# Splitting expert tokens into value and remainder before the scatter instead of per tile

## The diff under test

Normalising for the experts (g_normal) now applies weight and bias on VectorE, with two scalar_tensor_tensor passes in place of one tensor_scalar pass, and a new cell g_split makes the rounded value (VectorE) and the remainder (GpSimd) of all 512 tokens of a run. The scatter moves rows of 2 x 128 values; the tile read brings both parts; a tile takes four transposes and one ScalarE copy into t_parts, which the matmuls read. x_split is gone. The gathered results y_g have one buffer in place of two, so a run's gathers wait for the combination of the run before. The planned moments change too: scatters are 0.0175 apart instead of 0.0115, and at a group's start the last value product (pv) of the group before, its eviction (keep) and turn_out come after the first scores. The buffers of sorted rows are twice as large and are zeroed at the start by 12 transfers instead of 4.

```diff
@@ when_attention
-            if kt:
+            if step:
                 out.append((here + (1 - BURST) / TT / 8 + 0.005, ("pv", n, step - 1)))
-            elif t:
-                out += [(at + 0.02, ("pv", n, step - 1)), (here + 0.005, ("keep", n, t - 1)),
-                        (here + 0.035, ("turn_out", n, t - 1))]
+            if kt == 1 and t:
+                out += [(here + 0.005, ("keep", n, t - 1)), (here + 0.035, ("turn_out", n, t - 1))]
@@ when_routing
-             ("g_pick", 0.215), ("g_weigh", 0.245))
+             ("g_split", 0.205), ("g_pick", 0.22), ("g_weigh", 0.245))
@@ when_experts
-    out += [(b + 1.305 + 0.0115 * i, ("scatter", m, i)) for i in range(4 * TT)]
+    out += [(b + 1.305 + 0.0175 * i, ("scatter", m, i)) for i in range(4 * TT)]
...
-        out.append((at - 0.05 + 0.03 * odd, ("x_split", m, s)))
@@ build
-        tn = sb("tn", [P, 2, TT, C])
+        tn = sb("tn", [P, TT, C])
+        parts = sb("parts", [P, 2, TT, 2, C], F32R)
+        ln2_w = sb("ln2_w", [P, C])
+        ln2_b = sb("ln2_b", [P, C])
...
-        xg = sb("xg", [P, 2, HALVES, C])
-        tT_s = sb("tT_s", [P, 2, TILE])
-        t_hi = sb("t_hi", [P, 2, TILE], F32R)
-        t_lo = sb("t_lo", [P, 2, TILE], F32R)
+        xg = sb("xg", [P, 2, HALVES, 2, C])
+        t_parts = sb("t_parts", [P, 2, 2, TILE], F32R)
...
-        y_g = sb("y_g", [P, 2, 2, TT, C])
+        y_g = sb("y_g", [P, 2, TT, C])
...
-        xs = [nc.dram_tensor(f"xs{i}", (ROWS, C), F32).ap() for i in range(2)]
+        xs = [nc.dram_tensor(f"xs{i}", (ROWS, 2 * C), F32).ap() for i in range(2)]
@@ tensor_program: x_turn, hidden
-                for h in range(HALVES):
-                    last = pe.transpose(dst[:, P * h:P * (h + 1)], xg[:, tile % 2, h, :], ident[:])
+                for part in range(2):
+                    for h in range(HALVES):
+                        at = TILE * part + P * h
+                        last = pe.transpose(dst[:, at:at + P], xg[:, tile % 2, h, part, :], ident[:])
...
-                    pe.wait_ge(x_lo, tile + 1)
+                    pe.wait_ge(act_freed, act_ring.count("x_turn", m, s))
...
-                    pe.matmul(cols, hi, t_hi[:, tile % 2, :], start=True, stop=False)
-                    pe.matmul(cols, hi, t_lo[:, tile % 2, :], start=False, stop=False)
-                    last = pe.matmul(cols, lo, t_hi[:, tile % 2, :], start=False, stop=True)
+                    pe.matmul(cols, hi, t_parts[:, tile % 2, 0, :], start=True, stop=False)
+                    pe.matmul(cols, hi, t_parts[:, tile % 2, 1, :], start=False, stop=False)
+                    last = pe.matmul(cols, lo, t_parts[:, tile % 2, 0, :], start=False, stop=True)
@@ scalar_program: g_turn, x_turn
-                act.activation(tT, filled("g_turn", r)[:], ACT.Identity,
-                               bias=ln_wb[:, 3:4], scale=ln_wb[:, 2:3]).then_inc(act_freed, 1)
+                act.copy(tT, filled("g_turn", r)[:]).then_inc(act_freed, 1)
...
-                src = filled("x_turn", m, s)[:, 0:TILE]
-                if tile >= 2:
-                    act.wait_ge(x_lo, tile - 1)
-                act.activation(tT_s[:, tile % 2, :], src, ACT.Identity,
-                               bias=ln_wb[:, 3:4], scale=ln_wb[:, 2:3]).then_inc(act_freed, 1)
+                act.copy(t_parts[:, tile % 2, :, :].rearrange("p a t -> p (a t)"),
+                         filled("x_turn", m, s)[:]).then_inc(act_freed, 1)
@@ vector_program: g_normal, g_split, x_split
             def g_normal(r):
+                if r:
+                    dve.wait_ge(g_lo, r)
+                dve.wait_ge(g_root, r + 1)
+                for t in range(TT):
+                    last = dve.scalar_tensor_tensor(tn[:, t, :], z[:, r % 2, t, :], m_mv[:, t, 0:1], ln2_w[:],
+                                                    ALU.subtract, ALU.mult)
+                link(last)
+                for t in range(TT):
+                    last = dve.scalar_tensor_tensor(tn[:, t, :], tn[:, t, :], m_small[:, 2, t:t + 1], ln2_b[:],
+                                                    ALU.mult, ALU.add)
+                last.then_inc(g_normed, 1)
+
+            def g_split(r):
                 if r >= 2:
                     dve.wait_ge(xs_done, 16 * 4 * TT * (r // 2))
-                dve.wait_ge(g_root, r + 1)
-                normal(tn[:, r % 2], z[:, r % 2], m_mv, m_small[:, 2, :]).then_inc(g_normed, 1)
+                dve.wait_ge(g_normed, r + 1)
+                dve.tensor_copy(parts[:, r % 2, :, 0, :], tn[:]).then_inc(g_hi, 1)
...
-            def x_split(m, s):
-                tile = TILES * m + s
-                dve.wait_ge(act_freed, act_ring.count("x_turn", m, s))
-                if tile >= 2:
-                    before = tile - 2
-                    dve.wait_ge(act_filled, act_ring.count("hid", before // TILES, before % TILES, 1))
-                dve.tensor_copy(t_hi[:, tile % 2, :], tT_s[:, tile % 2, :]).then_inc(x_hi, 1)
...
-                dve.wait_ge(y_in[r % 2], 16 * 2 * TT * (r // 2 + 1))
+                dve.wait_ge(y_in, 16 * 2 * TT * (r + 1))
@@ pool_program: g_split, scatter, x_split, y_get
+            def g_split(r):
+                pool.wait_ge(g_hi, r + 1)
+                pool.tensor_tensor(parts[:, r % 2, :, 1, :], tn[:], parts[:, r % 2, :, 0, :].bitcast(F32),
+                                   ALU.subtract).then_inc(g_lo, 1)
...
-                                        tn[:, j // TT, j % TT, :], None).then_inc(xs_done, 16)
+                                        parts[:, j // TT, j % TT].rearrange("p a c -> p (a c)").bitcast(F32),
+                                        None).then_inc(xs_done, 16)
...
-            def x_split(m, s):
-                tile = TILES * m + s
-                pool.wait_ge(x_hi, tile + 1)
-                pool.tensor_tensor(t_lo[:, tile % 2, :], tT_s[:, tile % 2, :], t_hi[:, tile % 2, :].bitcast(F32),
-                                   ALU.subtract).then_inc(x_lo, 1)
...
-                    if r >= 2:
-                        pool.wait_ge(combined, r - 1)
+                    if r:
+                        pool.wait_ge(combined, r)
@@ sync_program: weights
-                        halves = dram.rearrange("(p h r) c -> p h (r c)", p=P, h=2)
-                        for h in range(2):
-                            sp.dma_start(halves[:, h, :], zeros[:, 0:ROWS * C // P // 2]).then_inc(zeroed, 16)
+                        pieces = dram.rearrange("(p h r) c -> p h (r c)", p=P, h=6)
+                        for h in range(6):
+                            sp.dma_start(pieces[:, h, :], zeros[:, 0:ROWS * 2 * C // P // 6]).then_inc(zeroed, 16)
```

More of the change, by code:

```diff
@@ L211, in when_experts @@
             out += [(at - 0.25, ("w_load", m, s)), (at - 0.16, ("x_load", m, s)), (at - 0.09, ("x_turn", m, s)),
-                    (at - 0.085, ("x_split", m, s)), (at, ("hid", m, s, 0)), (at + 0.02, ("hid", m, s, 1)),
+                    (at, ("hid", m, s, 0)), (at + 0.02, ("hid", m, s, 1)),
                     (at + 0.13, ("out", m, s, 0)), (at + 0.14, ("out", m, s, 1)), (at + 0.145, ("y_store", m, s))]
@@ L277, in build @@
         w_o = sb("w_o", [P, P])
-        ln_wb = sb("ln_wb", [P, 4])
+        ln_wb = sb("ln_wb", [P, 2])
         w_gate = sb("w_gate", [P, NE])
@@ L428, in build @@
         xg_in = [sem(f"xg_in{i}") for i in range(2)]
-        x_hi, x_lo = sem("x_hi"), sem("x_lo")
+        g_hi, g_lo = sem("g_hi"), sem("g_lo")
         y_kept = sem("y_kept")
         y_out = [sem(f"y_out{i}") for i in range(2)]
-        y_in, combined = [sem(f"y_in{i}") for i in range(2)], sem("combined")
+        y_in, combined = sem("y_in"), sem("combined")
         def retentions(n):
@@ L476, in _ @@
                 load(w_o[:], a["L0_ffn_w_o"])
-                for i, n in enumerate(("ln1_w", "ln1_b", "ln2_w", "ln2_b")):
+                for i, n in enumerate(("ln1_w", "ln1_b")):
                     load(ln_wb[:, i:i + 1], a["L0_ffn_" + n].rearrange("(p o) -> p o", o=1))
+                load(ln2_w[:], a["L0_ffn_ln2_w"].partition_broadcast(P))
+                load(ln2_b[:], a["L0_ffn_ln2_b"].partition_broadcast(P))
                 load(w_gate[:], a["L0_ffn_w_gate"])
@@ L750, in g_turn @@
                 pe.wait_ge(g_normed, r + 1)
-                transposes(for_act("g_turn", r), tn[:, r % 2]).then_inc(act_filled, 1)
+                transposes(for_act("g_turn", r), tn).then_inc(act_filled, 1)
             def g_logits(r):
@@ L1175, in turn_out @@
             def turn_out(n, t):
+                if NG * n + t:
+                    before = NG * n + t - 1
+                    dve.wait_ge(dve_freed, dve_ring.count("turn_out", before // NG, before % NG))
                 src = filled("turn_out", n, t)[:, 0:T].rearrange("p (q g r) -> p q g r", q=TT, g=G)
@@ L1275, in combine @@
                         at = TT * (r % 2) + tt
-                        last = dve.scalar_tensor_tensor(xs_r[:, tt, :], y_g[:, r % 2, k, tt, :],
```

(26 more changed lines are left out.)

## The computation

```python
def layer_norm(x, w, b, eps=1e-05):
    mu = jnp.mean(x, axis=-1, keepdims=True)
    var = jnp.mean(jnp.square(x - mu), axis=-1, keepdims=True)
    return (x - mu) * lax.rsqrt(var + eps) * w + b

def moe_ff(x, w_gate, w1, b1, w2, b2):
    t = x.reshape(B * T, D)
    probs = jax.nn.softmax(t @ w_gate, axis=-1)
    tw, ti = lax.top_k(probs, TOP_K)              # 2 of 8 experts
    tw = tw / jnp.sum(tw, axis=-1, keepdims=True)
    out = jnp.zeros_like(t)
    for e in range(N_EXPERTS):
        we = jnp.sum(jnp.where(ti == e, tw, 0.0), axis=-1)
        h = jax.nn.gelu(t @ w1[e] + b1[e]) @ w2[e] + b2[e]     # 128 -> 512 -> 128
        out = out + we[:, None] * h
    return out

h = x + attention(layer_norm(x, ln1_w, ln1_b), w_qkv, b_qkv, w_o, b_o)
return h + moe_ff(layer_norm(h, ln2_w, ln2_b), w_gate, w1, b1, w2, b2)
```

## The kernel as it stood

| | before |
|---|---|
| median of 3 runs | 4234.1 us (4221.93 to 4238.85) |
| profiled execution's own time | 4231.93 us |
| its span in the trace | 4230.0 us |
| mean granted TensorE clock | 0.89 of full speed |
| TensorE matmul busy | 3548.1 us (84%) |
| VectorE busy | 2629.6 us (62%) |
| ScalarE busy | 2569.8 us (61%) |
| GpSimd busy | 1719.1 us (41%) |
| chain that ended last | PE 62%, DVE 18%, ACT 8%, issue 6%, POOL 4% |

### Its profile

How to read it: one execution, slowest core, us unless ns; L and a number is a source line. 1 busy time by engine, 2 the same in 40 slices (tenths; PEclk the granted TensorE clock), 3 DMA queues, 4 the chain that set the end, 5 groups by cost and what they waited for, 6 DMA issues and landing times.

```text
span 4230.0 us, 66480 instructions
## 1 busy us (share of the span) xinstructions
PE 3548.1 (84%) x24880; PEld 2248.4 (53%) x24880; DVE 2629.6 (62%) x5650; ACT 2569.8 (61%) x4979; POOL 1719.1 (41%) x2148
## 2 busy tenths in 40 slices
PE   4888998888878889898998989898898888888865
PEld 2444565545545455565555656555565545455545
DVE  4666656666766666756667676656766767676521
ACT  1444666666657566665766666666666666666743
POOL 1112225253453534435353343524435353544445
PEclk8778999989889899898999989999898888888877
DMA  5000222222222222222222222222222222222335
GB/s 166 1 1 21 71 75 80 74 74 78 68 79 77 82 81 76 80 74 78 87 78 87 65 85 78 83 84 67 86 67 86 76 83 77 74 84 72 104 109 156
DMA packets 213796, 330.34 MB, mean 78 GB/s; under 512 B 23912, under 2 KB 170472, under 8 KB 213352
## 3 DMA queue, kind: packets, MB, share of 16 engines
q0 software_dynamic: 50944, 238.57, 17.2%
q1 hardware_dynamic: 162536, 87.53, 7.2%
HBM read 265.46 MB, written 63.19 MB: 78 GB/s over the span
## 4 chain that ended last, share of the span: by engine, by line
PE 62%; DVE 18%; ACT 8%; issue 6%; POOL 4%; DMA 1%; POOLq 0%; DVEq 0%; SPq 0%; ACTq 0%
PE bank L729 12%; PE bank L798 9%; PE bank L717 9%; DVE neg_max L1171 7%; PE bank L786 4%; PE bank L575 3%; PE bank L788 3%; PE bank L787 3%; ACT L873 2%; ACT probs L873 2%; PE bank L576 2%; PE bank L545 2%; PE two L697 2%; DVE tn L949 2%; PE two L641 1%
## 5 line engine op out<-in xcount | busy, mean ns | idle before, releaser
L1171 DVE TENSOR_REDUCE neg_max<-two 128x2 fp32r<-128x1024 f32 x1024 | 1249.0, 1223 | 942.2 <-PE two L697 933.7
L873 ACT ACTIVATE probs<-bank 128x512 f32<-128x512 f32 x2048 | 1112.8, 600 | 334.2 <-PE bank L717 328.8
L717 PE MATMUL bank<-Qs,Km 32*128 32x512 f32 x2048 | 659.0, 540 | 73.9 <-ACT probs L873 50.5
L798 PE MATMUL bank<-w_rows,hid 128*128 128x128 f32 x3840 | 618.2, 312 | 62.9 <-ACT probs L873 30.6
L798 PEld LDWEIGHTS bank<-w_rows,hid 128*128 128x128 f32 x3840 | 551.3, 219 | 175.9 <-ACT probs L873 69.7
L697 PE MATMUL two<-Km,Qs 32*128 32x512 f32 x2048 | 565.1, 546 | 75.0 <-DVE neg_max L1171 72.2
L729 PE MATMUL bank<-probs,val 128*32 128x512 f32 x4096 | 616.6, 677 | 0.0
L905 ACT ACTIVATE hid<-bank,w_rows 128x256 f32<-128x256 f32 x960 | 389.5, 475 | 243.0 <-PE bank L788 239.4
L1401 POOL TENSOR_TENSOR t_lo<-tT_s,t_hi 128x256 fp32r<-128x256 f32 x240 | 193.8, 807 | 804.3 <-DVE t_hi L1267 803.8
L717 PEld LDWEIGHTS bank<-Qs,Km 32*128 32x128 f32 x2048 | 257.1, 198 | 404.6 <-ACT probs L873 210.2
L786 PE MATMUL bank<-t_hi,w_rows 128*128 128x256 f32 x960 | 308.2, 321 | 145.6 <-issue 145.1
(11 more groups left out here) (260 smaller groups left out, 5815.2 us busy)
## 6 DMA issues: line engine op xcount, KB each, us to landing
xg<-xs SPq DMA_DIRECT2D x240, 128.0 KB
ys<-y_sb SPq DMA_DIRECT2D x240, 128.0 KB, 1.8
x<-in_x SPq DMA_DIRECT2D x16, 256.0 KB, 3.2
xs<-tn,row_of POOLq DMA_INDIRECT x256, 2.2
y_g<-ys,row_of POOLq DMA_INDIRECT x256, 2.5
out<-x SPq DMA_DIRECT2D x16, 256.0 KB, 2.5
xs<-x SPq DMA_DIRECT2D x4, 960.0 KB, 14.2
w_rows<-all_w,w_row_of POOLq DMA_INDIRECT x240, 5.2
```

Of the source, the lines that this page charges most:

```text
L717: pe.matmul(for_act("s", n, step, g)[:], Km[rows, t % 2, P * kt:P * (kt + 1)], Qs[rows, t % 2, :], start=True, stop=True).then_inc(act_fil ...
L798: last = pe.matmul(dst[:, 0:P], hid[:, tile % 2, c, P * h:P * (h + 1)], w2, start=(c == 0), stop=(c == HC - 1))
L873: act.activation(probs[:, step % 2, g, :], filled("s", n, step, g)[:], ACT.Exp, scale=SCALE).then_inc(act_freed, 1)
L1171: dve.tensor_reduce(neg_max[:, t % 2, qt, cols], filled("max", n, t, qt, half)[:].rearrange("p (g k) -> p g k", g=2), AX_X, ALU.max, negat ...
```

## Forecast, written ahead of the run

The prediction took TensorE's in-order queue to bound this stage. Its terms, 54 - 87 - 20 - 25 + 15 = -63 us, led from 4234 to about 4170 us; it predicted 4165 us, range 4080 to 4240.

## On the chip

The changed kernel takes 4063.83 us (median of 4 runs, 4059.92 to 4067.86) against 4236.07 us before on the same chip: a ratio of 0.96, 95% interval 0.9575 to 0.9624. That is faster by 172 us, where 69 us were forecast.

The account below looks back on a forecast made before the run.

Parts of the forecast that it names:

- the new place of the value product: Behind the next group's first scores, the value product fills part of the 50.5 us that scores wait for exponentials: -25 us.
- Tiles waiting behind GpSimd: Before a tile's first hidden-layer matmul, TensorE waits 145.1 us for t_lo, queued behind DMA issues; about 60% comes back: -87 us.
- 54 - 87 - 20 + 15: In us: added transposes +54, shorter tile waits -87, normalising and casts -20, zeroing and one gather buffer +15.
- Added transposes: On TensorE, four transposes per tile instead of two, 240 x 0.22 us, all on the path: +54 us.
- Normalising: On VectorE, the step ahead of a transpose becomes two passes and a cast, 240 casts go elsewhere: -20 us together.
- Start and end: Doubled zeroing of the sorted rows at the start, and one gather buffer instead of two: +15 us.
- The way to the other side: Tiles wait instead for later scatters or for gathers held by the combination: about 4300 us; slower had chance 0.13.

## Afterwards

### Why the prediction was wrong

**The main cause.** The change made the kernel 172 us faster, 4063.8 us instead of 4236.1 us, and most of that is TensorE's clock, kept up by the new order at the start of a group of heads (the last value product of the group before, its eviction and turn_out now behind the first scores). At the start of a group of heads TensorE runs short of work while ScalarE changes from the GELU to the exponential (table load 1.28 us). Before, the clock fell from 2.4 to 1.2 GHz 3 to 11 us behind 71 of 96 such starts; eight matmuls that take 1.16 us otherwise took 2.08. In the changed kernel it falls behind 28. Between the first and the last value product the time at 1.2 GHz went from 802 to 488 us. TensorE was busy for 730 us of the 802 and 434 us of the 488. If work takes 1.8 (2.08 against 1.16 us) to 2 times as long there, 130 to 148 us of the difference are what the slower clock had cost; this is an estimate. Without the added transposes, TensorE's busy time between the first and the last value product fell by 199 us; what the remaining 50 to 70 us are is not shown.

**What shows that it is the clock.** With the new order alone the kernel took 4149.7 us, 88 us less, although TensorE idled 30 us longer; with only the eviction and turn_out moved it took 4203.1 us, 29 us less, so the 88 us are not the value product's alone. And the kernel before, with the value product left where it was and four useless matmuls of about 1 us put into the dip, took 4183.1 us, 49 us less than without them; with eight useless transposes there instead, 4161.9 us. TensorE's idle time stayed (537 and 547 us against 535); the time at 1.2 GHz fell from 802 to 485 and 454 us. And of the falls behind the starts, those that came behind the place of the added work fell from 56 to 9 and 7, while those ahead of it, which the work can't prevent, did not (15 before, 28 and 27 with it).

**The step that failed.** The prediction gave the new place of the value product 25 us, as work to fill the 50.5 us that scores wait for exponentials. Those waits stayed: 49.8 us after the change. The new order was worth 88 us by itself and 123 us on top of the rest of the change, the split of the tokens ahead of the scatter (4186.5 us with the split alone, 4063.8 us with both). The sum had no term for the clock at all: idle time was counted once, by its length, and the slower matmuls behind it not. That put the result 101 us under the forecast of 4165 us and 16 us under the range.

**Tiles waiting behind GpSimd: a real wait, but not the main effect.** The prediction read the 145 us of idle time before the hidden layer's first matmul as a wait for a subtraction queued behind DMA issues on GpSimd, and hoped for 87 us of it. After the change that wait is 0.7 us, and with the split alone TensorE's idle time fell by 100 us. The row that named the cause stood behind the last value product, where 33.5 of the 145.1 us lie. With only the subtraction moved from GpSimd to VectorE the wait halved to 69.6 us and the time fell by 22 us; what the other half waited for was not tried apart. The split with all that goes with it gave 51 us, with a clock that stayed as low (840 us at 1.2 GHz). The prediction's terms for it (54 - 87 - 20 + 15) gave 38, which is near, but in part because errors cancel, as the next terms show.

**Added transposes: right size, too dear.** They added 58 us to TensorE's busy time, 54 us were forecast. Counted in full as time they were too dear: doubling them once more, 115 us of TensorE time, cost 58 us, and part of that was the clock (573 us at 1.2 GHz instead of 488).

**Normalising: right for VectorE, not for TensorE.** The prediction took 20 us off, for two passes and a cast in place of one pass and 240 casts. VectorE's time for these did fall by 23 us (93.2 + 76.7 before, 97.2 + 36.5 + 13.3 after). But the first pass is as slow as the single one was (818 ns against 787), the second adds 347 ns, and TensorE's wait for the normalised tokens rose from 18.2 to 41.1 us. What the pair is worth in time was not run apart.

**Start and end: the right size in total, at the other end.** 15 us were put down to zeroing and to the single gather buffer. The first value product came no later (129.6 us against 130.9). The part behind the last value product grew from 173 to 190 us (192 with the split alone, 181 with the new order alone). TensorE's longest wait there, 23.4 us for sorted rows, passes mostly while GpSimd issues the last pair's scatters: the last starts at 3918.3 us, the tile read at 3920.7, the matmul at 3926.1. How much of the 17 us is this wait's and how much the single gather buffer's was not tried apart.

**The way to the other side came only at the end.** The prediction's slower case had the old wait come back under another name. Behind the last value product it did: 33.5 us before the hidden layer and 11.3 us for sorted rows became 0.7 and 55.1 us. Between the first and the last value product it did not; the new waits for the GELU (49.8 us) belong to the new order (24.8 us with it alone, none with the split alone), and the clock paid for more than they took.

### What to carry to other kernels

Beside each engine's idle time read the granted clock in narrow stretches, and count where it falls: a dip that costs under a microsecond itself can put microseconds of matmuls behind it at half speed, again in each round. Before changing a dependency there, move independent TensorE work into the dip, or try it with useless work: if the kernel gets faster with added matmuls while idle time stays, the clock is what is to be won. Check that it is the falls behind the added work that go; one start with a fall and one without prove nothing. Two changes to such a kernel need not add up (51 and 88 us here, 172 together), so run each alone before putting a gain down to one.

### What the runs showed of the hardware

The clock fell though TensorE was hardly idle. At one group start (the second group of run 15) of the kernel before, TensorE was busy for 3.47 and 3.33 us of two stretches of 4 us, with no gap over 0.69 us; the clock was 1.00 in the first, 0.70 in the second and 0.50 in the stretch behind them. In the kernel with four useless matmuls in each dip, the same two stretches show 3.42 and 3.38 us busy, in the changed kernel 3.56 and 3.31, and the clock stays at 1.00 in all three stretches. From the start's first matmul to the moment of the fall TensorE had run the same matmuls with the same gaps in the first two of these kernels. The busy time of a stretch of this profile doesn't tell whether the clock will hold.

The Trainium skill, "TensorE: Matmul & The Clock Gate", section "HAM oscillation — how this bites in real kernels", tells of a kernel in which the clock falls again in every tile, because TensorE waits for a DMA in each. The recurrence agrees with this trace (71 of 96 group starts); at the start shown the gaps are waits for ScalarE of 0.51 and 0.69 us, and no long wait for a DMA.

The same page, section "Part 4: PE-mode transpose", says that transposes don't count as busy for the clock in the way that matmuls do. In this case they did as well: eight useless transposes (128x128, f32) in the dip left 34 falls behind 96 starts and 454 us at the lower clock, four useless matmuls there 37 and 485 us, and neither of them, in the kernel before, 71 and 802 us. The measurement decides.
